# Keyed attention: when a turn's first chunk of value matmuls is issued

## The chip, the cores and the metric

The kernel runs on one core of a Trainium2 chip. The metric is the device time of one execution in microseconds (us); the median of several executions is compared. The engines are named as the profile names them: PE is TensorE's matmul stream, PEld its weight loads, ACT is ScalarE, DVE is VectorE, POOL is GpSimd and SP is SyncE, which issues the DMAs.

## The reference, cut to what matters

The program is a small gated transformer with four stages, A to D, on 1024 tokens of 128 features. The change touches stage A alone, a cross attention from the 1024 tokens to 6404 context rows, with 16 heads of width 8:

```python
q = (x @ Wq).reshape(B, N, HEADS, hd).transpose(0, 2, 1, 3)        # x is layer-normed
k = (context @ Wk).reshape(B, M, HEADS, hd).transpose(0, 2, 1, 3)
v = (context @ Wv).reshape(B, M, HEADS, hd).transpose(0, 2, 1, 3)
scores = jnp.einsum('bhid,bhjd->bhij', q, k) * scale
scores = jnp.where(context_mask[:, None, None, :], scores, max_neg)
attn = jax.nn.softmax(scores, axis=-1)
out = jnp.einsum('bhij,bhjd->bhid', attn, v).transpose(0, 2, 1, 3).reshape(B, N, DIM) @ Wo
```

The result, times tanh of a gate, is added to x. Stages B (windowed attention with a feed-forward part), C (a second cross attention) and D (a mixture of experts) follow one after another.

## The kernel before, in words

**What a turn is.** Stage A is the function `keyed_attention`. The heads are handled in four groups of four heads, the tokens in two halves of 512, and the 6404 keys in 51 chunks of 128. For each group and half (eight "halves" in all, numbered u = 0 to 7) the keys are walked in 17 turns of three chunks, so there are 136 turns. A turn has 3 chunks times 4 heads = 12 blocks of 128 keys by 512 tokens. These 12 blocks are cut otherwise for the scores: four steps (k = 0 to 3) of three blocks each.

**Scores.** `score(n, u, half, k)` (L613) writes the three blocks of step k of turn n with three bf16 matmuls into one of two PSUM buffers, `psS[k % 2]` of 128x1536. Each of these matmuls uses 64 of the array's 128 rows, and neighbours use different halves of the rows. Below, S0 to S3 are these steps, and a prime marks the next turn (S0').

**Exponentials.** ACT (L389 to L393) takes one 128x1536 step at a time from `psS[k % 2]`, applies Exp, and writes it to `probs[:, k, :]` in SBUF. These are E0 to E3. An exponential waits for two things: that its scores are there (`scored`), and that the value matmuls which read the same quarter of `probs` one turn earlier are done (`pvs`): E0' waits for the first chunk's values, E1' for the second's, E2' and E3' for the third's.

**Values.** `values(half, n, c)` (L625) is V0, V1 or V2 for chunk c of the turn: for each of four heads an fp32 matmul with a 128x32 weight, each in its own 32 columns of the array, accumulating in one PSUM bank `acc[:, half, :]`. The profile shows each fp32 matmul as two instructions, so a chunk is 8 PE instructions. Chunk 0 holds blocks 0 to 3, so V0 reads what E0 and E1 wrote; V1 reads E1 and E2; V2 reads E2 and E3.

**Order on PE.** PE executes in the order in which `turn` (L648) writes its work. In step k it waits for exponential k of this turn (which frees `psS[k % 2]`), issues the scores two steps ahead, and then, from k = 1 on, the values of chunk k - 1. With "|" where PE waits for an exponential, one turn is:

```
wait E0: S2 | wait E1: S3 V0 | wait E2: S0' V1 | wait E3: S1' V2
```

**First turn of a half.** With `first=True`, step 0 also clears the accumulator (L635) and computes the denominators of the half before (L639), which waits for DVE's copy of that half's sums (L507); after step 3 the half before is projected (L644). DVE executes in order too, and ahead of the first of those copies stand four row sums over the key mask (L476) whose data come by DMA.

**Staging.** POOL copies each chunk's keys into `KT` (L319) and values into `VS` (L323) once PE has used what lies there, in the order K0 K1 K2 V0 V1 V2 of every turn.

Of the kernel before, what the change touches and what calls it, by code (L numbers as in the profile page):

```python
# [77 lines left out]
def keyed_attention(nc, pre, x, ident, zero, d):  # L78
# [7 lines left out]
    with ExitStack() as ctx:  # L86
# [432 lines left out]
        def _(pe):  # L519
# [93 lines left out]
            def score(n, u, half, k):  # L613

                if k == 0:
                    pe.wait_ge(q_staged, u + 1)
                for r, c, j in blocks_of(k):
                    if r == 0 or j == 0:
                        pe.wait_ge(k_staged, n * BODY + c + 1)
                    rows = slice(LANES * (j % 2), LANES * (j % 2) + LANES)  # L620
                    last = pe.matmul(psS[k % 2][:, r * HALF:(r + 1) * HALF], KT[rows, c, j // 2, :],  # L621
                                     QT[rows, half, j // 2, :], start=True, stop=True)
                last.then_inc(scored, 1)

            def values(half, n, c):  # L625
                pe.wait_ge(staged, n * BODY + c + 1)
                for j in range(GROUP):
                    b = c * GROUP + j
                    last = pe.matmul(acc[SLOT * j:SLOT * (j + 1), half, :], VS[:, c, SLOT * j:SLOT * (j + 1)],  # L629
                                     probs[:, b // 3, b % 3 * HALF:(b % 3 + 1) * HALF], start=False, stop=False, skip_group_check=True)  # L630
                last.then_inc(pvs, 1)

            def clear(half, u):
                pe.wait_ge(tail_done, u + 1)
                pe.matmul(acc[:, half, :], zero[:, 0:P], zero[:, :], start=True, stop=False, skip_group_check=True)  # L635

            def denominators(half, u):
                pe.wait_ge(sums_ready, u + 1)
                pe.matmul(acc[:, half, :], pick[:, :], accS[:, :], start=True, stop=True, skip_group_check=True).then_inc(den_done, 1)  # L639

            def project(half, u, g):
                pe.wait_ge(out_ready, u + 1)
                for t in range(4):
                    last = pe.matmul(acc[:, half, t * P:(t + 1) * P], accS[:, t * P:(t + 1) * P],  # L644
                                     wo[:, bass.ds(g, 1), :].rearrange("p o n -> p (o n)"), start=True, stop=True, skip_group_check=True)
                last.then_inc(proj_done, 1)

            def turn(g, half, i, following, first=False):  # L648

                u = g * 2 + half
                n = u * TURNS + i
                for k in range(STEPS):
                    pe.wait_ge(exps, n * STEPS + k + 1)
                    if k + 2 < STEPS:
                        score(n, u, half, k + 2)
                    else:
                        score(n + 1, *following, k + 2 - STEPS)
                    if first and k == 0:
                        clear(half, u)  # L660
                        if half == 0:
                            with pe.If(g > 0):
                                denominators(1, u - 1)
                        else:
                            denominators(0, u - 1)
                    if k:
                        values(half, n, k - 1)
                if first:
                    if half == 0:
                        with pe.If(g > 0):  # L670
                            project(1, u - 1, (g + GROUPS - 1) % GROUPS)
                    else:
                        project(0, u - 1, g)
# [3 lines left out]
            with pe.Fori(0, GROUPS) as g:  # L677
                for half in range(2):
                    u = g * 2 + half
                    turn(g, half, 0, (u, half), first=True)  # L680
                    with pe.Fori(1, TURNS - 1) as i:
                        turn(g, half, i, (u, half))
                    turn(g, half, TURNS - 1, (u + 1, 1 - half))
# [1470 lines left out]
```

## Time and profile before

| | us |
|---|---|
| median of 3 runs | 2184.03 |
| lowest and highest of them | 2182.34 and 2186.27 |
| the profiled execution's own time | 2183.39 |
| its span in the trace | 2181.6 |
| PE busy, ACT busy, DVE busy in the span | 1836.1, 1302.1, 908.7 |

The span reaches from the first instruction to the last; the profiled execution took 1.8 us more than its span. Busy times are sums over four stages with different limits, so no engine's share of the whole span tells what bounds stage A. Stage A takes about the first 880 us of the span.

### The profile page before, as it was taken

The numbers are of one execution on the slowest core, as the hardware profiler recorded it, in microseconds if no ns is written. First come the engines' busy times: TensorE is split into PE (matmuls) and PEld (weight loads), VectorE is DVE, ScalarE is ACT, GpSimd is POOL, SyncE is SP. The second block draws the span as 40 slices with busy tenths as digits, with TensorE's granted clock in tenths as the row PEclk, the third lists the DMA queues.
The fourth block names the chain that finished last, engine by engine and source line by source line (L and its number), as shares of the span: only waits on it lengthen the run. The fifth ranks groups of instructions, "written<-read, shape, count | busy, mean of one in ns | idle before, by whom it ended". The sixth has DMA issues, their size and how long they took to land. (4 is left out here: it accounts for less than half of the span.)

```text
span 2181.6 us, 34393 instructions
## 1 busy us (share of the span) xinstructions
PE 1836.1 (84%) x9908; PEld 720.4 (33%) x9908; DVE 908.7 (42%) x1101; ACT 1302.1 (60%) x1542; POOL 508.3 (23%) x1063
## 2 busy tenths in 40 slices
PE   6893999999999999157777777479999999976997
PEld 3310111111111111046656566333333333343333
DVE  5219010101101010667767676336767766643322
ACT  4792999999999999135545555244444444411221
POOL 2331333333333333010000000033333333310000
PEclk9996999999999999568878877679999999987999
DMA  6562530000000000400000000340000000001211
GB/s 173 98 120 54 71 46 0 0 0 0 0 0 0 0 0 0 122 0 1 1 1 0 0 0 1 76 142 1 0 0 0 0 0 0 0 1 52 69 48 34
DMA packets 48306, 60.58 MB, mean 28 GB/s; under 512 B 10144, under 2 KB 41482, under 8 KB 47202
## 3 DMA queue, kind: packets, MB, share of 16 engines
q1 hardware_dynamic: 48258, 60.02, 11.9%
q8 instruction: 20, 0.33, 0.1%
q14 instruction: 28, 0.23, 0.0%
HBM read 51.77 MB, written 6.67 MB: 27 GB/s over the span
## 5 line engine op out<-in xcount | busy, mean ns | idle before, releaser
L393 ACT ACTIVATE a_probs<-a_psS 128x1536 f32<-128x1536 f32 x544 | 735.4, 1459 | 63.4 <-PE a_psS L621 62.2
L629 PE MATMUL a_acc<-a_probs,a_VS 128*32 128x512 f32 x3264 | 435.1, 605 | 0.0
L621 PE MATMUL a_psS<-a_QT,a_KT 64*128 64x512 bf16 x1638 | 327.4, 385 | 31.1 <-ACT a_probs L393 27.5
L1783 DVE TENSOR_TENSOR c_ring<-c_ring 128x1024 f32<-128x1024 f32 x160 | 235.3, 1502 | 114.2 <-ACT c_ring L1670 114.2
L507 DVE COPY a_accS<-a_acc 128x512 f32<-128x512 f32 x8 | 5.5, 690 | 597.7 <-PE a_acc L629 597.7
L1670 ACT ACTIVATE c_ring<-c_psS 128x1024 f32<-128x1024 f32 x176 | 179.7, 1021 | 91.6 <-PE c_psS L1888 54.0
L621 PEld LDWEIGHTS a_psS<-a_QT,a_KT 64*128 64x128 bf16 x1638 | 60.4, 93 | 437.4 <-ACT a_probs L393 196.4
L323 POOL COPY a_VS<-a_V 128x36 f32 x408 | 88.9, 218 | 437.1 <-PE a_acc L629 437.1
L1882 PE MATMUL c_psS<-c_QP,c_KT 64*128 64x512 f32 x712 | 189.1, 630 | 0.4 <-issue 0.4
L319 POOL COPY a_KT<-a_K 128x256 bf16 x408 | 152.9, 400 | 104.8 <-PE a_psS L621 101.5
L1927 PE MATMUL c_acc<-c_ring,c_VS 128*64 128x512 f32 x704 | 172.2, 606 | 2.2 <-ACT c_ring L1670 2.2
L913 POOL TENSOR_TENSOR b_t<-b_qk,b_tab 128x512 f32<-128x512 f32 x32 | 42.1, 1335 | 401.9 <-DVEq L1061 401.9
L1324 ACT ACTIVATE d_sg<-d_ps 128x512 f32<-128x512 f32 x64 | 38.2, 597 | 141.4 <-PE d_ps L1413 141.4
L629 PEld LDWEIGHTS a_acc<-a_probs,a_VS 128*32 128x32 f32 x3264 | 64.2, 108 | 173.7 <-issue 166.9
L1576 POOL COPY c_KS<-c_ctxT 96x128 f32 x80 | 58.1, 726 | 221.0 <-PE c_psK L1903 221.0
L1882 PEld LDWEIGHTS c_psS<-c_QP,c_KT 64*128 64x128 f32 x712 | 58.1, 186 | 112.5 <-ACT c_ring L1670 58.4
L1376 DVE TENSOR_TENSOR d_hT<-d_sg,d_ps 128x512 f32<-128x512 f32 x64 | 44.0, 687 | 121.9 <-ACT d_sg L1324 121.9
L476 DVE TENSOR_REDUCE seen<-a_K 128x13 f32<-128x13312 uint8 x4 | 55.8, 14012 | 82.3 <-DMA a_K<-in_full_mask 82.3
L1199 PE MATMUL b_psV<-b_v,b_eT 128*128 128x64 f32 x512 | 72.3, 309 | 18.0 <-ACT b_eT L941 18.0
L1659 ACT ACTIVATE c_KT<-c_psK 128x128 f32<-128x128 f32 x89 | 24.7, 277 | 101.9 <-PE c_psK L1903 101.9
L1770 DVE RECIPROCAL c_rden<-c_psN 128x512 f32<-128x512 f32 x18 | 60.4, 3357 | 43.6 <-PE c_psN L1935 43.6
L1199 PEld LDWEIGHTS b_psV<-b_v,b_eT 128*128 128x128 f32 x512 | 69.7, 222 | 21.7 <-ACT b_eT L941 18.9
(339 smaller groups left out, 2359.3 us busy)
## 6 DMA issues: line engine op xcount, KB each, us to landing
a_K<-a_k_parts SPq DMA_DIRECT2D x36, 208.0 KB
a_K<-in_full_mask SPq DMA_DIRECT2D x4, 1664.0 KB, 13.6
c_mask<-in_full_mask SPq DMA_DIRECT2D x1, 6656.0 KB, 28.9
d_w<-in_d_w SPq DMA_DIRECT2D x24, 256.0 KB, 3.6
a_k_parts<-a_K SPq DMA_DIRECT2D x11, 384.0 KB
d_wb<-d_wscratch SPq DMA_DIRECT2D x8, 512.0 KB, 5.1
a_K<-a_tail SPq DMA_DIRECT2D x6, 416.0 KB
c_ctxT<-in_ctxT SPq DMA_DIRECT2D x1, 2496.0 KB, 13.6
```

The lines of the kernel that those rows point to most:

```text
L319: pool.tensor_copy(KT[:, c, :, :], K[:, bass.ds(g * 2, 2), bass.ds((i * BODY + c) * P, P)]).then_inc(k_staged, 1)
L323: pool.tensor_copy(VS[:, c, :].rearrange("p (j n) -> p j n", n=SLOT)[:, :, 0:HD + 1], V[:, bass.ds(i * BODY + c, 1), bass.ds(g * GROUP, GR ...
L393: act.activation(probs[:, k, :], psS[k % 2][:, :], ACT.Exp).then_inc(exps, 1)
L621: last = pe.matmul(psS[k % 2][:, r * HALF:(r + 1) * HALF], KT[rows, c, j // 2, :], QT[rows, half, j // 2, :], start=True, stop=True)
L629: last = pe.matmul(acc[SLOT * j:SLOT * (j + 1), half, :], VS[:, c, SLOT * j:SLOT * (j + 1)], probs[:, b // 3, b % 3 * HALF:(b % 3 + 1) * H ...
L1199: last = pe.matmul(psV[:, f], eT[:, 2 * i + w, :], v[:, (c - 2 - (c + w) % 2) % VRING, f], start=(w == 0), stop=(w == 1))
L1576: pool.tensor_copy(KS[:, s, :], ctxT[:, bass.ds(c * P, P)]).then_inc(staged, 1)
L1670: act.activation(probs[:, s, :, b * HALF:(b + 1) * HALF], psS[:, b, :, :], ACT.Exp).then_inc(exps, 1)
L1770: dve.reciprocal(rden[:, b * HALF:(b + 1) * HALF], psN[:, :]).then_inc(den_read, 1)
L1783: dve.tensor_tensor(dsum[:, :, cols], dsum[:, :, cols], probs[:, s, :, cols], ALU.add).then_inc(summed, 1)
L1882: last = pe.matmul(psS[:, b, j, :], KT[rows, s, :], QP[rows, b * HALF:(b + 1) * HALF], start=True, stop=stop, skip_group_check=not stop)
L1927: last = pe.matmul(acc[f, b * HALF:(b + 1) * HALF], VS[:, s, f], probs[:, s, j, b * HALF:(b + 1) * HALF], start=False, stop=False, skip_gr ...
```

## The change

In `turn`, the values of the first chunk are no longer issued in step 1; they are issued in step 2, directly ahead of those of the second chunk.

```diff
@@ -663,8 +663,8 @@
                                 denominators(1, u - 1)
                         else:
                             denominators(0, u - 1)
-                    if k:
-                        values(half, n, k - 1)
+                    for c in ((), (), (0, 1), (2,))[k]:
+                        values(half, n, c)
                 if first:
                     if half == 0:
                         with pe.If(g > 0):
```

The order of a turn on PE becomes:

```
wait E0: S2 | wait E1: S3 | wait E2: S0' V0 V1 | wait E3: S1' V2
```

No instruction is added or removed, and no wait's condition is changed.

## Rows read from the trace of the kernel before

**Rows 1.** Windows of stage A: from:to and length, busy us (instructions) by engine, clock, DMA.
```profile
174.00:216.00 42.00, 4.79 (x14) 1.04 (x10) 39.83 (x5) 2.40 (x2) 1.94 (x4) 0.57 0.04 5
...
316.00:402.00 86.00, 82.65 (x577) 14.55 (x576) 0.75 (x1) 85.41 (x64) 28.07 (x95) 1.00 0.00 0
```

**Rows 2.** Timeline, steady turns: start, duration, engine, line, tiles, shapes, count, idle before.
```profile
443.26 0.60 PE L621 MATMUL a_psS<-a_QT,a_KT 64*128 64x512 bf16 x3 [0.18 <-ACT a_probs L393]
...
443.80 0.16 PEld L629 LDWEIGHTS a_acc<-a_probs,a_VS 128*32 128x32 f32 x8 [0.42 <-issue]
443.80 1.07 PE L629 MATMUL a_acc<-a_probs,a_VS 128*32 128x512 f32 x8
...
444.80 0.60 PE L621 MATMUL a_psS<-a_QT,a_KT 64*128 64x512 bf16 x3
...
445.33 1.07 PE L629 MATMUL a_acc<-a_probs,a_VS 128*32 128x512 f32 x8
...
447.86 0.60 PE L621 MATMUL a_psS<-a_QT,a_KT 64*128 64x512 bf16 x3
...
448.66 0.60 PE L621 MATMUL a_psS<-a_QT,a_KT 64*128 64x512 bf16 x3 [0.20 <-ACT a_probs L393]
```

**Rows 3.** Timeline of ACT alone, single exponentials of the same turns.
```profile
443.12 1.45 ACT L393 ACTIVATE a_probs<-a_psS 128x1536 f32<-128x1536 f32 x1
444.47 1.45 ACT L393 ACTIVATE a_probs<-a_psS 128x1536 f32<-128x1536 f32 x1
...
447.13 1.47 ACT L393 ACTIVATE a_probs<-a_psS 128x1536 f32<-128x1536 f32 x1
448.49 1.45 ACT L393 ACTIVATE a_probs<-a_psS 128x1536 f32<-128x1536 f32 x1
...
464.65 1.45 ACT L393 ACTIVATE a_probs<-a_psS 128x1536 f32<-128x1536 f32 x1
```

**Rows 4.** Timeline, the first turn of half u = 2.
```profile
402.06 0.60 PE L621 MATMUL a_psS<-a_QT,a_KT 64*128 64x512 bf16 x3
...
403.56 1.02 PE L639 MATMUL a_acc<-a_accS,a_pick 128*128 128x512 f32 x2
...
404.51 0.60 PE L621 MATMUL a_psS<-a_QT,a_KT 64*128 64x512 bf16 x3
...
405.15 4.51 ACT L393 ACTIVATE a_probs<-a_psS 128x1536 f32<-128x1536 f32 x3 [1.00 <-PE a_psS L621]
...
409.10 1.16 PE L644 MATMUL a_acc<-a_wo,a_accS 128*128 x8
...
410.19 0.82 PE L621 MATMUL a_psS<-a_QT,a_KT 64*128 64x512 bf16 x6
...
410.83 2.79 ACT L393 ACTIVATE a_probs<-a_psS 128x1536 f32<-128x1536 f32 x2 [1.17 <-PE a_psS L621]
```

**Rows 5.** Timeline of PE in stage C: value matmuls with 64 columns, one after another.
```profile
1501.28 1.94 PE L1927 MATMUL c_acc<-c_ring,c_VS 128*64 128x512 f32 x8
...
1519.86 1.08 PE L1927 MATMUL c_acc<-c_ring,c_VS 128*64 128x512 f32 x4
```

**Rows 6.** Timeline of DVE in stage A: mask sums, and the copies that end halves.
```profile
156.73 55.80 DVE L476 TENSOR_REDUCE seen<-a_K 128x13 f32<-128x13312 uint8 x4 [82.31 <-DMA a_K<-in_full_mask]
212.44 0.68 DVE L507 COPY a_accS<-a_acc 128x512 f32<-128x512 f32 x1
...
307.96 0.69 DVE L507 COPY a_accS<-a_acc 128x512 f32<-128x512 f32 x1 [85.39 <-PE a_acc L629]
...
873.38 0.69 DVE L507 COPY a_accS<-a_acc 128x512 f32<-128x512 f32 x1 [85.39 <-PE a_acc L629]
```

**Rows 7.** Timeline of PE around the end of half u = 0.
```profile
174.31 0.60 PE L621 MATMUL a_psS<-a_QT,a_KT 64*128 64x512 bf16 x3
174.84 1.13 PE L635 MATMUL a_acc<-zero 128*128 128x512 f32 x2
213.18 2.08 PE L639 MATMUL a_acc<-a_accS,a_pick 128*128 128x512 f32 x2 [37.21 <-DVE a_accS L507]
```

**Rows 8.** Page, costliest groups: count | busy us, mean ns of one | idle before, releaser.
```profile
L629 PEld LDWEIGHTS a_acc<-a_probs,a_VS 128*32 128x32 f32 x3264 | 64.2, 108 | 173.7 <-issue 166.9
```

## The prediction

> **What bounds the kernel now.** I read the windows of stage A first, then the timeline of one steady turn, then the exponentials one by one, then the first turn of a half, and last the places where a half ends. The windows [rows 1] show a half with two engines nearly full: in 86 us PE is busy 82.65 and ACT 85.41, at a granted clock of 1.00, with no DMA. Shares that close don't say which engine sets the pace; the timeline does.
>
> In a steady turn [rows 2] the scores S3 start at 443.26 after 0.18 of waiting for ACT, V0 follows at 443.80, S0' at 444.80, V1 at 445.33; one more pair (S1', V2) of the same spacing leads to S2' at 447.86, and the next S3' at 448.66 again waits 0.20 for ACT. So PE is idle once in a turn, and the turn lasts 5.39 (448.66 - 443.26 = 5.40). Four turns from E2 at 443.12 to E2 at 464.65 [rows 3] give 21.53 / 4 = 5.38.
>
> The exponentials [rows 3] lie end to end: E2 to E3 1.35, then two intervals of 1.33 (444.47 to 447.13), each row lasting 1.45 to 1.47 as it overlaps the next by a tenth. E1' to E2' is 1.36 to 1.39: there ACT waits a little. S2' ends at 447.86 + 0.60 = 448.46 and E2' starts at 448.49, 0.03 later. And E1' ends at 447.13 + 1.47 = 448.60 with S3' starting at 448.66, 0.06 later. This closes a loop over two turns: from S3 through V0, S0', V1, S1', V2, S2' to E2' is 448.49 - 443.26 = 5.23 of PE; from there E2', E3', E0'' and E1'' are 1.35 + 1.33 + 1.33 + 1.47 = 5.48 of ACT, and 0.06 more to the next S3. 10.77 / 2 = 5.385, which is the turn that is measured. PE alone would need 5.20 and ACT alone some 5.34, so there is almost no slack, and the two halves of `psS` let PE be only one step ahead.
>
> **The change, part by part.** No instruction goes or comes; V0 (8 PE instructions) is moved behind E2 and S0'. I follow the new order from the end of E2, t = 0.
>
> *PE after E2.* S0' starts at 0.06 (as S3 behind E1). V0 starts 0.53 after S0' [rows 2], at 0.59. V1 comes directly behind V0. The trace of stage A has no two chunks of values in a row, so their spacing v is bounded: from above by 1.00, the spacing from a V to the next S, where the array's tile shape changes [rows 2]; the nearest row is stage C [rows 5], where four fp32 value instructions of 64 columns take 1.08 and eight take 1.94, so the second four add 0.86. Four of 64 columns fill the same array time as eight of 32 (1.08 against 1.07), so I take v = 0.86. V1 starts at 1.45, S1' at 2.45 (V to S 1.00), V2 at 2.98, S2' at 3.98, and S2' ends at 4.58.
>
> *ACT.* E3 ends at 1.34. E0' now has to wait for V0, which ends at 0.59 + 1.07 = 1.66, so it starts near 1.70 instead of 1.24. E1' could start 1.33 later at 3.03, but S1' ends at 2.45 + 0.60 = 3.05, so it starts at 3.09. E2' could start at 4.42, but S2' ends at 4.58, so it starts at 4.62 and ends, with 1.45, at 6.07. Then the next turn begins alike: S3' has been done since 5.2 (E1' ends at 4.56), and PE stands idle from there to 6.13.
>
> So the new loop is closed within one turn: E2 -> S0' -> V0 -> V1 -> S1' -> V2 -> S2' -> E2', 0.06 + 0.53 + 0.86 + 1.00 + 0.53 + 1.00 + 0.60 + 0.04 + 1.45 = 6.07, against 5.38: **+0.69 for each turn**. In the old loop an exponential of 1.45 stood beside PE's work; in the new one it stands in series with all but S3 and the wait for E1.
>
> *First turn of a half* [rows 4]. Before, S3 starts at 404.51, behind the denominators, and the next turn's E2' at 410.83: 6.32. After: E2 is long done there, so S0' follows S3 at once; six score matmuls take 0.82 (410.19), so V0 starts at 0.82 - 0.07 = 0.75, V1 at 1.61, S1' at 2.61, V2 at 3.14, the projection at 4.14, S2' 1.09 behind it (410.19 - 409.10) at 5.23, ending at 5.83, and E2' at 5.87: 0.45 sooner. The other end of the half, from the last turn's E2 through V2 to the next half's S2 and the denominators (402.06 to 404.51, the same work as before), is one +0.69 more.
>
> *How many halves.* Halves end 94.24 apart, (873.38 - 307.96) / 6 [rows 6]. The first one is covered: PE finishes it near 175 and then waits 37.21 for DVE [rows 7], whose four mask sums run from 156.73 to 212.44 behind their DMA [rows 6]. Seventeen turns more of 0.69, 11.7, fit in the 37; without this cover they would cost 11.7. So seven halves count: each 16 x 0.69 - 0.45 = 10.6, together **+74**.
>
> *What costs nothing.* POOL copies the chunk's values after V0, now some 0.9 later in the turn; V0' needs them at 6.66, five us later. Its key copies stay in order and are wanted a turn ahead. The only wait that changes hands is E0' on V0, 0.46 late; behind it in ACT's queue is E1', which S1' holds to 3.09 anyway. Stages B to D move as a whole.
>
> Sum against the profiled execution: 2183.4 + 74 = 2257.6; the median of the runs shown is 0.6 above that execution, so 2258.
>
> **A rule against the spacing I took.** The weights of a chunk are loaded in front of its matmuls: 8 loads, 0.16 in all, within V0's own time [rows 2], and one load is 108 ns [rows 8]. The Trainium skill, page "TensorE: Matmul & The Clock Gate", section "Part 3: Packing small matmuls — row/col tiling", says that a weight load overlaps running matmuls only where its row group differs. V0 and V1 use the same rows, so by that rule V1's weights would wait until V0 is through. The trace speaks against it here, since the eight loads of one chunk, all on the same rows, are done while its first matmuls run [rows 2]. What that mechanism would cost stands below as a rival.
>
> **The rivals.**
> 1. *Values can't follow values closely.* If V1's weights are loaded only after V0 has ended, v is 1.07 + 0.11 = 1.18 instead of 0.86: 0.32 more, times 16 x 7 = 112 turns, +36: 2294. For it: no such pair in stage A. Against it: stage C's second four at 0.86. Chance 0.07.
> 2. *Faster: PE was the limit, and fewer changes of tile shape free it.* A V behind a V costs 0.14 less than an S behind a V (1.00 - 0.86), and one S to V passage of some 0.10 goes too, so PE's 5.20 falls to about 4.96. That would decide if ACT didn't have to wait for the longer burst: S0' V0 V1 S1' end at 3.05, and an unhindered E1' starts at about 2.57, so the burst would have to be 0.5 shorter or `psS` one step deeper. If it did decide, ACT's 5.34 is the floor: -0.04 x 112 - 7 x 0.45 = -8: 2176. Chance 0.03. The Trainium skill, page "TensorEngine Tiling (Array Packing)", section "Key Properties", says that a change of tiling mode drains TensorE. The 0.14 agrees in direction, and by that alone the change would gain.
> 3. *It does nothing that shows,* because something else already holds each turn as the DMA holds the first half. In seven halves the windows show no DMA and no other releaser than PE and ACT [rows 1]: 2184. Chance 0.03.
> 4. *The clock falls.* PE would stand idle 0.9 in each turn instead of 0.2. The clock fell to 0.57 in the 42 us in which PE waited 37 on end [rows 1, 7], and the denominators behind that took 2.08 instead of 1.02 [rows 4, 7]; in steady turns it is 1.00. At a mean of 0.9 the 4.52 of PE in the loop would cost 0.50 more, 112 x 0.5 = 56: 2314. Chance 0.04.
>
> **How the numbers follow.** The forecast keeps 0.83. Its own range: nine hand-overs read to 0.01 or 0.02 make some 0.08 per turn, 9 us to either side; v up to 1.00 adds 16. That is 2246 to 2276. To hold 8 times in 10 and take in part of rival 1, I widen it to 2243 to 2282. A measurement of this kernel can tell about 0.2% (4 us) from no change. Faster: rival 2, 0.03. Same: rival 3, 0.03. Slower: the rest, 0.94.
>
> **What would show it.** In the changed kernel's steady turn: period 6.05 to 6.10; S2 and S3 each alone behind a wait for ACT; S0', V0, V1 in a row with V0 to V1 0.86; PE idle about 0.9 ahead of S0'; ACT idle about 0.4 to 0.5 ahead of E0' (released by V0), little ahead of E1', 0.2 ahead of E2' (released by S2'). Halves end about 104.9 apart, the first L507 copy stays near 212.4, the clock stays at 1.00. It would be wrong if E0' started at its old time, or if V1 started 1.1 or more behind V0.

## The result, and the profile after

The changed kernel takes 2265.4 us (median of 4, 2262.9 to 2269.0) against 2183.2 for the kernel before (median of 4): a ratio of 1.0376, 95% interval 1.0357 to 1.0396. It is 82 us slower. The forecast was 2258, range 2243 to 2282.

The window of a half in stage A of the changed kernel, away from its first turn (columns as in [rows 1]):

```profile
328.00:424.50 96.50, 80.83 (x572) 16.15 (x573) 0.00 (x0) 87.43 (x64) 26.97 (x92) 1.00 0.00 0
```

Where PE and ACT were both almost full [rows 1], now neither is: PE 80.8 and ACT 87.4 of 96.5. The clock is still 1.00, and no DMA runs.

The timeline of a steady turn, answering [rows 2]:

```profile
440.72 0.60 PE L621 MATMUL a_psS<-a_QT,a_KT 64*128 64x512 bf16 x3 [0.95 <-POOL a_KT L319]
441.25 0.16 PEld L629 LDWEIGHTS a_acc<-a_probs,a_VS 128*32 128x32 f32 x8 [0.42 <-issue]
441.25 1.92 PE L629 MATMUL a_acc<-a_probs,a_VS 128*32 128x512 f32 x16
441.70 0.13 PEld L629 LDWEIGHTS a_acc<-a_probs,a_VS 128*32 128x32 f32 x4 [0.30 <-issue]
442.13 0.13 PEld L629 LDWEIGHTS a_acc<-a_probs,a_VS 128*32 128x32 f32 x4 [0.30 <-issue]
...
443.11 0.60 PE L621 MATMUL a_psS<-a_QT,a_KT 64*128 64x512 bf16 x3
...
443.64 1.06 PE L629 MATMUL a_acc<-a_probs,a_VS 128*32 128x512 f32 x8
...
444.64 1.28 PE L621 MATMUL a_psS<-a_QT,a_KT 64*128 64x512 bf16 x6
...
445.64 1.11 POOL L319 COPY a_KT<-a_K 128x256 bf16 x3 [0.38 <-PE a_psS L621]
...
446.87 0.60 PE L621 MATMUL a_psS<-a_QT,a_KT 64*128 64x512 bf16 x3 [0.95 <-POOL a_KT L319]
```

The reader sees S0' at 440.72, V0 and V1 as one row of 16 at 441.25, S1' at 443.11, V2 at 443.64, S2' at 444.64 (with S3' in the same row), and then PE idle for 0.95 until the next S0' at 446.87. The turn takes 6.15 (446.87 - 440.72) where it took 5.38.

The exponentials of ACT alone, answering [rows 3]:

```profile
442.46 1.45 ACT L393 ACTIVATE a_probs<-a_psS 128x1536 f32<-128x1536 f32 x1 [0.54 <-PE a_acc L629]
443.81 1.44 ACT L393 ACTIVATE a_probs<-a_psS 128x1536 f32<-128x1536 f32 x1
445.28 1.45 ACT L393 ACTIVATE a_probs<-a_psS 128x1536 f32<-128x1536 f32 x1
446.62 1.44 ACT L393 ACTIVATE a_probs<-a_psS 128x1536 f32<-128x1536 f32 x1
448.61 1.45 ACT L393 ACTIVATE a_probs<-a_psS 128x1536 f32<-128x1536 f32 x1 [0.54 <-PE a_acc L629]
```

E0' at 442.46 waits 0.54 for V0; E2' comes at 445.28, 0.04 after S2' ended (444.64 + 0.60) and 0.12 later than E1' alone would let it; from E3' to the next E0' the wait is there again.

The first turn of a half, answering [rows 4] (by the copies it is that of u = 3 in both traces), and the DVE copies that end halves, answering [rows 6]:

```profile
426.87 0.82 PE L621 MATMUL a_psS<-a_QT,a_KT 64*128 64x512 bf16 x6
...
427.63 1.92 PE L629 MATMUL a_acc<-a_probs,a_VS 128*32 128x512 f32 x16
...
430.37 0.69 DVE L511 TENSOR_TENSOR a_accS<-a_accS,a_rden 128x512 f32<-128x512 f32 x1
...
431.26 1.15 PE L644 MATMUL a_acc<-a_wo,a_accS 128*128 x8 [0.18 <-DVEq L512]
...
432.98 2.79 ACT L393 ACTIVATE a_probs<-a_psS 128x1536 f32<-128x1536 f32 x2 [1.33 <-PE a_psS L621]
```

```profile
210.69 0.68 DVE L507 COPY a_accS<-a_acc 128x512 f32<-128x512 f32 x1
...
318.12 0.69 DVE L507 COPY a_accS<-a_acc 128x512 f32<-128x512 f32 x1 [97.72 <-PE a_acc L629]
...
956.47 0.69 DVE L507 COPY a_accS<-a_acc 128x512 f32<-128x512 f32 x1 [97.72 <-PE a_acc L629]
```

A half takes (956.47 - 318.12) / 6 = 106.39 instead of 94.24. The first half still ends at the mask sums, 210.69 against 212.44, so its own slowdown costs nothing. From that copy to the last one it is 745.8 against 660.9: 84.8 more in seven halves. Behind stage A both kernels take 1308.2 to the end of the span, so all of the loss is here.

### The profile page after: what moved, and what is told of

Same layout as the page of the kernel before. It is cut to its first block and busy times, and to the rows that moved or that the text cites. A ratio compares the mean times of both kernels' runs of the same rounds, so it can differ in the third digit from the quotient of the medians.

```text
span 2264.7 us, 34393 instructions
## 1 busy us (share of the span) xinstructions
PE 1824.2 (81%) x9908; PEld 736.8 (33%) x9908; DVE 908.5 (40%) x1101; ACT 1326.5 (59%) x1542; POOL 508.9 (22%) x1063
## 5 line engine op out<-in xcount | busy, mean ns | idle before, releaser
L393 ACT ACTIVATE a_probs<-a_psS 128x1536 f32<-128x1536 f32 x544 | 759.5, 1448 | 122.1 <-PE a_acc L629 70.6
L629 PE MATMUL a_acc<-a_probs,a_VS 128*32 128x512 f32 x3264 | 407.4, 602 | 0.0
L629 PEld LDWEIGHTS a_acc<-a_probs,a_VS 128*32 128x32 f32 x3264 | 78.3, 109 | 198.4 <-issue 196.7
```

The costliest lines, as they stand in the source:

```text
L393: act.activation(probs[:, k, :], psS[k % 2][:, :], ACT.Exp).then_inc(exps, 1)
```

## The experiments

The forecast's main step is a loop, a closed chain of PE and ACT that ends where it began one turn later. The experiments move the groups of values about and see whether each loop's sum comes out, and settle the 0.08 by which the turn missed its sum.

```diff
                 for k in range(STEPS):
+                    if k == 2:
+                        pe.wait_ge(q_staged, following[0] + 1)
+                        pe.wait_ge(k_staged, (n + 1) * BODY + 1)
                     pe.wait_ge(exps, n * STEPS + k + 1)
```

(and `score` leaves those two waits out there).

What was expected:

> The change, with PE's waits for the staged keys and queries put ahead of its wait for E2, so that the first matmul of S0' waits for E2 alone. In the changed kernel the steady turn takes 6.15 (E0' to E0' in its trace) where the loop gave 6.07; the difference is the passage from the end of E2 to S0', 0.14 where 0.06 was assumed. Theory: between E2's signal and S0' PE's sequencer still has an instruction of its own to run (a wait that carries the next threshold) and that costs the 0.08; then the turn falls to about 6.07, halves from 106.4 to about 105.1, and the time from 2265 to about 2256. Rival: POOL's copies of the next keys, the last of which ends 0.12 ahead of S0', hold it; then the turn stays at 6.15 and the time at 2265.

Measured: 2256.7 us against 2182.0 for before, ratio 1.0342 (1.0328 to 1.0356); halves 104.97. Its steady timeline:

```profile
440.40 0.60 PE L621 MATMUL a_psS<-a_QT,a_KT 64*128 64x512 bf16 x3 [0.87 <-POOL a_KT L319]
...
445.32 1.11 POOL L319 COPY a_KT<-a_K 128x256 bf16 x3 [0.38 <-PE a_psS L621]
...
446.46 0.60 PE L621 MATMUL a_psS<-a_QT,a_KT 64*128 64x512 bf16 x3 [0.87 <-POOL a_KT L319]
```

The turn is 6.06, the sum of the forecast (6.07). The profile still names POOL's key copies as the releaser, as it did in the changed kernel. But of that row of three copies S0' waits for the first alone, done by about 445.7; the third only happens to end (446.43) next to E2. With the edit E2 ends at 446.40 and S0' starts 0.06 later. So the 0.08 was what PE's sequencer had to run between E2's signal and the matmul. In the kernel before PE had no idle time at S0', and it cost nothing.

**The new order in first turns only**, the old one in the other 16:

```diff
-                    for c in ((), (), (0, 1), (2,))[k]:
+                    for c in (((), (), (0, 1), (2,)) if first else ((), (0,), (1,), (2,)))[k]:
```

What was expected:

> The new order in the first turn of each half only, the old order in the other 16. Theory (the loop): the first turn is a chain of PE that waits for no exponential, so there the grouping only saves changes between scores and values: from S3 to the next E2' 6.11 instead of 6.32, halves 94.0 instead of 94.24, the time 2182, 1.5 below before, less than can be told by time but to be read in the halves. Rival (each grouped pair costs 0.76 wherever it stands): halves 95.0, the time 2188.5.

Measured: 2180.0 against 2182.0, ratio 0.9988 (0.9979 to 0.9998). The copies that end its halves:

```profile
307.21 0.69 DVE L507 COPY a_accS<-a_acc 128x512 f32<-128x512 f32 x1 [85.38 <-PE a_acc L629]
...
871.57 0.69 DVE L507 COPY a_accS<-a_acc 128x512 f32<-128x512 f32 x1 [85.38 <-PE a_acc L629]
```

A half is 94.06, 0.18 less than before. The same grouping that costs 0.76 in a steady turn gains where PE alone is the chain, so the pair has no fixed price.

**V1 held back instead of V0**, behind S1' and in front of V2:

```diff
-                    for c in ((), (), (0, 1), (2,))[k]:
+                    for c in ((), (0,), (), (1, 2))[k]:
```

What was expected:

> The old place for V0, but V1 held back and issued with V2 behind E3 and S1'. Theory (the loop): E3 -> S1' -> V1 -> V2 -> S2' -> E2' -> E3', 0.06 + 0.53 + 0.86 + 1.00 + 0.60 + 0.04 + 1.35 + 1.45 = 5.89 a turn, halves 102.3, the time about 2240: two thirds of what the change costs, as an exponential more (E2' and E3') stands on the loop but one pair of S and V less. Rival 1: a pair of chunks costs the same wherever it stands, 0.76 a turn: 2265. Rival 2: only V0's lateness costs, as E0' waits for it; with V0 in its old place the time stays at 2183.

Measured: 2242.2, ratio 1.0278 (1.0263 to 1.0294). Two S1' of it, with the pair and the exponential that waits for V1:

```profile
442.46 0.60 PE L621 MATMUL a_psS<-a_QT,a_KT 64*128 64x512 bf16 x3 [0.55 <-ACT a_probs L393]
...
442.99 1.92 PE L629 MATMUL a_acc<-a_probs,a_VS 128*32 128x512 f32 x16
...
444.20 5.48 ACT L393 ACTIVATE a_probs<-a_psS 128x1536 f32<-128x1536 f32 x4 [0.46 <-PE a_acc L629]
...
444.85 0.60 PE L621 MATMUL a_psS<-a_QT,a_KT 64*128 64x512 bf16 x3
...
448.39 0.60 PE L621 MATMUL a_psS<-a_QT,a_KT 64*128 64x512 bf16 x3 [0.55 <-ACT a_probs L393]
```

A turn takes 5.93 against the loop's 5.89. Both rivals fall: it is neither the pair's fixed price (2265) nor V0's lateness alone (2183). But the path that closes is not the one expected. S2' ends at 445.45, while E2' starts at 445.55, 1.35 behind E1' and without a gap; so S2' doesn't hold it. The path is E3, S1', V1, E1', E2', E3': E1' starts 1.21 behind V1, and 0.05 + 0.53 + 1.21 + 1.35 + 1.33 + 1.46 = 5.93. By the terms of the forecast, with 1.07 + 0.04 for V1 to E1', that path would take 5.83 and lie below the other.

**All three chunks at the end of the turn:**

```diff
-                    for c in ((), (), (0, 1), (2,))[k]:
+                    for c in ((), (), (), (0, 1, 2))[k]:
```

What was expected:

> All three chunks of values issued behind E3 and S1'. Theory (the loop): now E0' itself waits on V0 and the exponentials carry the loop: E3 -> S1' -> V0 -> E0' -> E1' -> E2' -> E3', 0.06 + 0.53 + 1.07 + 0.04 + 1.34 + 1.33 + 1.35 + 1.45 = 7.17 a turn, halves 122.8, the time about 2383 (the first half, 30 longer, still fits into its cover of 37). Rival: the cost goes with the number of chunks held back (two steps of lateness for V0 and one for V1 instead of one for V0), three times 0.76: a turn of 7.67, the time about 2440; or the burst simply grows by one spacing of 0.86: 7.0, 2360.

Measured: 2524.3, ratio 1.157 (1.1552 to 1.1587), far above every figure expected. Its windows, 4 us each, and two of its S1':

```profile
520.00:524.00 4.00, 3.34 (x28) 0.86 (x27) 0.00 (x0) 2.20 (x3) 0.44 (x2) 1.00 0.00 0
...
528.00:532.00 4.00, 3.93 (x19) 0.98 (x23) 0.00 (x0) 0.90 (x2) 0.22 (x1) 0.50 0.00 0
```

```profile
520.79 0.60 PE L621 MATMUL a_psS<-a_QT,a_KT 64*128 64x512 bf16 x3 [0.66 <-ACT a_probs L393]
521.33 2.78 PE L629 MATMUL a_acc<-a_probs,a_VS 128*32 128x512 f32 x24
...
522.54 5.48 ACT L393 ACTIVATE a_probs<-a_psS 128x1536 f32<-128x1536 f32 x4 [1.80 <-PE a_acc L629]
...
528.07 1.03 PE L621 MATMUL a_psS<-a_QT,a_KT 64*128 64x512 bf16 x3 [0.29 <-ACT a_probs L393]
529.04 5.09 PE L629 MATMUL a_acc<-a_probs,a_VS 128*32 128x512 f32 x24
```

The turn from 520.79 to 528.07, begun at full clock, takes 7.28, near the loop's 7.17; the rest is again the hand-over from V0 to E0', 1.21 (521.33 to 522.54) instead of 1.11. But then the granted clock falls to 0.50, the lower of its two levels, and 24 values take 5.09 instead of 2.78; over 500 to 600 us the clock is 0.83 on the mean. So in a turn at full clock the loop holds, and a second cost, the fourth rival of the forecast, comes on top. A smaller part is the first half: its copy waits for PE and comes at 220.53, so the cover of 37 did not suffice as expected. The Trainium skill, page "TensorE: Matmul & The Clock Gate", section "HAM oscillation — how this bites in real kernels", tells of a kernel whose waits for DMA between bursts of matmuls bring the slow clock back each time. The 0.50 and 1.00 that change places here agree with that, but here PE waits for exponentials, in a turn at full clock three times, for 0.62 to 0.82 each, and no run separates what sets the fall off.

**A version that beats both.** In a first turn ACT waits for PE, so work taken out of PE there comes off the time. Beside the new order in first turns only, the clearing matmul of each half is left out; the half's first values start the accumulation and take over its wait:

```diff
-                        clear(half, u)
...
-                                     probs[:, b // 3, b % 3 * HALF:(b % 3 + 1) * HALF], start=False, stop=False, skip_group_check=True)
+                                     probs[:, b // 3, b % 3 * HALF:(b % 3 + 1) * HALF], start=(u is not None), stop=False, skip_group_check=True)
```

What was expected:

> The new order in first turns only, and the clearing matmul of a half (1.0 of PE) left out: the first chunk's values of a half start the accumulation themselves. Theory: a half's first turn is a chain of PE that ACT waits for (E3 idle 1.00, E2' idle 1.34), so what is taken out of PE ahead of S3 comes off the time, up to where the denominators wait for DVE's copy: S2 ends near 401.8 and the copy at 402.0, so S3 comes at about 402.95 instead of 403.63, 0.7 a half, seven halves, 2180 - 5 = 2175. Rival: the DVE chain (reciprocal and product, 4.1) that ends just ahead of the projection holds the end of the turn whatever PE does; then the gain is below 0.2 a half and the time stays at 2179 to 2180.

Measured: 2174.1 against 2182.4, ratio 0.9963 (0.9950 to 0.9977). Its halves:

```profile
307.91 0.69 DVE L507 COPY a_accS<-a_acc 128x512 f32<-128x512 f32 x1 [85.38 <-PE a_acc L631]
...
869.21 0.69 DVE L507 COPY a_accS<-a_acc 128x512 f32<-128x512 f32 x1 [85.38 <-PE a_acc L631]
```

93.55 a half, 0.51 below first turns alone, where 0.7 was expected. The denominators now wait for DVE's copy, and the projection stands in its old place behind them. The last of these copies comes 4.2 sooner than before, which is about half of the gain in the times. The rest is not shown to come from the edit: what follows the last copy, and no edit touches, takes between 1302.6 and 1308.8 in the profiled executions of this document, 1303.0 here and 1308.2 before.

Moving the denominators behind S3 and the projection behind the next turn's S2' goes one step further:

```diff
-                    if first and k == 0:
-                        clear(half, u)
+                    if first and k == 1:
...
+                    if second and k == 0:
...
+                                project(1, u - 1, (g + GROUPS - 1) % GROUPS)
```

What was expected:

> As the one without the clearing matmul, and in the first turn the denominators go behind S3 and the projection behind the next turn's S2'. Theory: S3 no longer waits for the denominators, so E3 follows E2 without its idle 1.00; S2' no longer waits for DVE's chain and the projection, so E2' starts 1.7 sooner; the projection then delays S3' by some 0.3 and a few of the following exponentials, so about 1.0 a half is left beyond the order in first turns alone, more with luck: 2168 to 2174. Rival: PE has only 0.2 of slack in a turn, so the 1.1 of the projection is paid in full wherever it stands; then as without the clearing matmul, 2175.

Measured: 2176.9, ratio 0.9973 (0.9960 to 0.9986); halves 93.24 ((866.30 - 306.85) / 6), 0.31 less than without the move where 1.0 was expected. ACT's idle ahead of E2' falls to 0.17, but E0' now waits 0.70 for V0. The gain of 2 us in stage A is not to be seen in the times, whose interval overlaps the one above.

## Why the prediction was right, point by point

**The loop, right.** E2, S0', V0, V1, S1', V2, S2', E2' is the chain that sets the turn: with the sequencer's work out of the way it measures 6.06 against 6.07. E0' waits for V0 and E2' for S2', as forecast. In the two other arrangements a chain closes through an exponential that waits for values; with 1.21 for that hand-over its sums are 5.93 and 7.27, and 5.93 and, at full clock, 7.28 are measured.

**The spacing of V0 and V1, right.** 16 value instructions take 1.92 against 1.07 for 8 [rows 2], so v is 0.85, where 0.86 was taken from stage C [rows 5]. V1's weights are loaded at 441.70 and 442.13, while V0's matmuls run on the same rows. So the rule weighed from the Trainium skill ("TensorE: Matmul & The Clock Gate", Part 3), that a weight load overlaps running matmuls only where its row group differs, doesn't hold for these 32-column tiles, and rival 1 falls.

**The passage from E2 to S0', mis-sized.** It was taken as 0.06 from S3 behind E1 and is 0.14 (445.28 + 1.45 to 446.87). 16 turns in 7 halves at 0.08 are 9 us, most of the difference between the 74 forecast and the 84.8 measured. With it the turn is 6.15 and the half 106.39, outside the 6.05 to 6.10 and above the 104.9 named as signs.

**The first turn, mis-sized.** It was to be 0.45 shorter and is 0.21 shorter: S3 to E2' 6.11 (426.87 to 432.98) instead of 6.32. The forecast had the projection 4.14 behind S3; it comes at 4.39, since it waits for DVE's chain (the product ends at 431.06), which PE now overtakes. 7 x 0.24 = 1.7. Together 74 + 9 + 1.7 = 84.7.

**The passage from V0 to E0', mis-sized, at no cost here.** It was taken as 1.07 + 0.04 from V0's start and is 1.21 (441.25 to 442.46). So E1' was not held by S1', which ended at 443.71, but followed E0' by 1.35; E2' still had 0.12 to spare, and only the arrangements above pay for it. V0 itself is not later: POOL's copy that waits for it starts 1.40 behind V0's start in both kernels (443.80 to 445.20, and 441.25 to 442.65).
**The first half, right.** It is covered by the mask sums. That their copy came 1.75 earlier in this execution is why the whole is 83.1 in the spans and not 84.8.

**The faster rival.** Fewer changes of tile shape do save PE time (0.18 a half in first turns alone), but a steady turn can't use it: the burst S0' V0 V1 takes 2.39 up to S1' (440.72 to 443.11), longer than the one exponential of 1.45 that two score buffers leave beside it.

**The clock.** It held at 1.00 with PE idle 0.95 a turn; with all values last it didn't.

**A misreading and a sum.** Rival 3 was put aside because seven halves show no DMA. The window of the half u = 1 in the kernel before does show some (222 to 308 us: DMA share 0.54), but with PE busy 82.66 and ACT 85.64 in 86 us it is as full as the one without DMA [rows 1], so nothing hung on it. And 9 to either side with 16 more upward make a range of 2249 to 2283, not 2246 to 2276.

## What to carry to other kernels

Where two engines hand work to each other through two buffers, write down the closed chain and add it up over as many turns as it takes to close: near balance, the place of a piece of work decides more than its amount. Work that is grouped pays where one engine alone is the chain and costs where it pushes a hand-over past the time of one buffer. When a hand-over comes onto the chain that was hidden before, look at the instruction that carries the wait: it may not be the matmul.

## What the runs showed that was not expected

At S0', a wait that sits on a sequencer's instruction, with arithmetic between it and the matmul, cost 0.08 more than the same wait on the matmul itself (0.14 against 0.06). An exponential that waits for values starts 1.21 behind them where 1.11 was expected, and this decided which path closed with V1 held back. The releaser that the profile names for PE's idle time at S0' (POOL's key copies) was not what held it. And with all values last, three idle stretches of 0.62 to 0.82 in a turn at full clock went with a granted clock that fell to 0.50 again and again (0.83 on the mean), while one stretch of 0.95 a turn in the changed kernel left it at 1.00.
